# Transposed y and second-pair input by VectorE block transposes and a DMA round trip, with weights laid out by columns

**Profiler page.** The page is one execution under the profiler, slowest core; times in us unless marked ns, Lnnn a source line. Parts: engine busy times, 40 slices in busy tenths (PEclk is TensorE's granted clock), DMA queues, the critical chain, the costliest instruction groups (busy, mean ns, idle before and its releaser), DMA issues.

```text
span 535.2 us, 15990 instructions; the slowest of 8 cores (532.6 to 535.2 us)
## 1 busy us (share of the span) xinstructions
PE 521.1 (97%) x5160; PEld 483.8 (90%) x5160; DVE 465.7 (87%) x1268; ACT 476.2 (89%) x1765; POOL 298.4 (56%) x482
## 2 busy tenths in 40 slices
PE   8999999999999999999999999999999999999993
PEld 8989989999999999999999999999999999998772
DVE  3576898989989999989999899898989889899986
ACT  4666899998899999999998999998899799999893
POOL 0035637574565576665655655667565528577652
PEclk9999999999999999999999999999999999999997
DMA  7985012220211210102101010001100111000001
GB/s 194 229 255 135 2 33 76 76 61 3 61 47 31 59 33 21 34 29 61 32 31 32 18 31 18 32 32 32 31 18 16 33 32 33 16 19 15 19 32 61
DMA packets 19266, 27.06 MB, mean 51 GB/s; under 512 B 3504, under 2 KB 18736, under 8 KB 19184
## 3 DMA queue, kind: packets, MB, share of 16 engines
q1 hardware_dynamic: 19184, 26.03, 17.4%
HBM read 19.44 MB, written 6.29 MB: 48 GB/s over the span
## 4 chain that ended last, share of the span: by engine, by line
PE 86%; DMA 5%; ACT 5%; issue 1%; DVE 1%; SPq 1%; POOL 1%; POOLq 0%; ACTq 0%; DVEq 0%
PE W L601 12%; PE W L602 12%; PE W L603 12%; PE W L764 7%; PE W L592 5%; PE W L594 5%; PE W L593 5%; PE S L682 5%; PE W L778 4%; PE W L703 4%; PE W L754 4%; PE S L689 4%; DMA xT<-in_xT 3%; ACT L L909 2%; PE W L721 2%; PE W L788 2%
## 5 line engine op out<-in xcount | busy, mean ns | idle before, releaser
L909 ACT ACTIVATE L<-W,mG 128x128 f32<-128x128 f32 x384 | 141.3, 418 | 2.7 <-DVE mG L1089 2.1
L1185 POOL TENSOR_TENSOR pT<-pT,rT 128x384 f32<-128x384 f32 x64 | 53.6, 855 | 99.6 <-DVE rT L1007 99.5
L909 ACT ACTIVATION_READ_ACCUMULATOR L<-W,mG 128x1 f32 x384 | 98.0, 259 | 0.0
L1080 DVE COPY_PREDICATED_SCALAR W<-nota,masked 128x512 f32 x96 | 70.9, 744 | 11.0 <-ACT W L898 10.5
L1201 POOL TENSOR_TENSOR hw<-th,rows 128x768 f32<-128x768 f32 x32 | 59.1, 1845 | 37.7 <-ACT th L893 37.0
L860 ACT ACTIVATE pT<-S,mT 128x128 f32<-128x128 f32 x192 | 69.5, 404 | 1.0 <-DVE mT L1000 0.8
L1089 DVE TENSOR_REDUCE mG<-W 128x4 f32<-128x512 f32 x96 | 65.1, 681 | 1.1
L917 ACT ACTIVATE ptG<-W 128x512 f32<-128x512 f32 x96 | 59.6, 638 | 5.5 <-PE W L764 5.2
L898 ACT ACTIVATE W<-W 128x512 f32<-128x512 f32 x96 | 57.2, 619 | 1.1 <-PE W L754 0.8
L764 PE MATMUL W<-ident,L 128*128 128x128 f32 x384 | 57.1, 274 | 0.8 <-ACT L L909 0.5
L1000 DVE CUSTOM_DVE_ANT_0 S<-S,nota 128x128 f32<-128x128 f32 x192 | 49.9, 316 | 1.7 <-PE S L682 1.6
(11 more groups left out here) (167 smaller groups left out, 1877.7 us busy)
## 6 DMA issues: line engine op xcount, KB each, us to landing
x<-in_x SPq DMA_DIRECT2D x16, 192.0 KB, 3.5
mid<-tail SPq DMA_DIRECT2D x16, 192.0 KB, 2.4
x<-mid SPq DMA_DIRECT2D x16, 192.0 KB, 2.6
out<-tail SPq DMA_DIRECT2D x16, 192.0 KB, 2.0
xT<-in_xT SPq DMA_DIRECT2D x13, 192.0 KB, 3.5
ws<-in_L_gnn_Wq SPq DMA_DIRECT2D x6, 192.0 KB, 5.6
ws<-in_L_gnn_Wk SPq DMA_DIRECT2D x6, 192.0 KB, 6.2
ws<-in_L_gnn_Wv SPq DMA_DIRECT2D x6, 192.0 KB, 7.0
```

Of the source, the lines that this page charges most:

```text
L909: done = av(L[:, v % NL, a, :], bank[f"logits{t}", v][:, i * 128:(i + 1) * 128], ACT.Exp, bias=mG[:, v % NG, a:a + 1], accum_out=lG[:, v % ...
L1080: vec.copy_predicated(four(bank[f"logits{t}", v][:, :]), nota[:, v % GRAPHS, :].unsqueeze(1).to_broadcast([128, GB, 128]), masked[:, :].un ...
```

**Timings so far.**

| what | value |
|---|---|
| time, median of 3 runs | 537.19 us (536.55 to 537.85) |
| the profiled execution | 537.1 us, span 535.2 us |
| TensorE (PE) matmul busy | 521.1 us, 97% of the span |
| ScalarE (ACT) busy | 476.2 us, 89% |
| VectorE (DVE) busy | 465.7 us, 87% |
| GpSimd (POOL) busy | 298.4 us, 56% |
| DMA share of 16 engines, first queue | 17.4% |
| share of the chain that ended last | PE 86%, DMA 5%, ACT 5% |

**Task.**

```python
def attention(x, Wq, bq, Wk, bk, Wv, bv, Wf, bf, adj):       # 6 heads of 64
    q, k, v = _heads(x @ Wq + bq), _heads(x @ Wk + bk), _heads(x @ Wv + bv)
    scores = einsum('bhqd,bhkd->bhqk', q, k) / sqrt(64)
    probs = softmax(scores + where(adj, 0.0, -9e15)[:, None], axis=-1)
    return merge(einsum('bhqk,bhkd->bhqd', probs, v)) @ Wf + bf

def gat(y, adj, W, b, w_src, w_dst, H_w, H_b):               # 12 heads of 32
    h = einsum('bnd,ade->bane', y, W)
    th = tanh(h)
    attn = th @ w_src + swapaxes(th @ w_dst, 2, 3)
    attn = softmax(where(adj, leaky(attn, 0.2), -999.0), axis=-1)
    out = elu(merge(einsum('banm,bame->bane', attn, h) + b))
    gate = sigmoid(y @ H_w.T + H_b)
    return gate * out + (1.0 - gate) * y

y = layernorm(x + attention(x, ...)); x = layernorm(y + gat(y, ...))   # layers 0 and 1
y = layernorm(x + attention(x, ...)); x = layernorm(y + gat(y, ...))   # layers 2 and 3
```

**Change tried.** The y of units 0 to 28 is no longer transposed by TensorE. VectorE transposes it in 32x32 blocks (`y_blocks`), one DMA writes the block form to a DRAM tensor and a second one brings it back with the blocks in their places, in runs of 96 elements. The output of units 0 to 15 takes the same way (`x_blocks`, `turn_x`, `load_x_T`) to be the transposed input of the second pair. The features then stand in another order in the k-tiles, and the host arranges the rows of the weights that meet them accordingly. The last three y are written a second time in that order and transposed by TensorE as before. ScalarE takes the high part from SBUF. The low part is made by GpSimd for y of units 0 to 28 and for x of units 4 to 31. Weight pieces are columns (all k-tiles of 128 output features) in place of k-tiles, so that the first projection waits for one piece at a time, and there are two staging buffers in place of three. The warming groups of TensorE number 53 in place of 56, 21 of them ahead of the first projection in place of 25. The lists of steps of all engines are ordered anew.

```diff
-WSLOTS, NSTAGE, BANKS = 8, 3, 6
+WSLOTS, NSTAGE, BANKS = 8, 2, 6
+LATE, EARLY = UNITS - 3, 4
...
+        y_low = lambda v: (g_yTl, v + 1) if v < LATE else (d_yTl, v - LATE + 1)
+        x_low = lambda v: (d_xTl, v + 1) if v < EARLY else (g_xTl, v - EARLY + 1)
+        blocks_T = lambda ap: ap.rearrange("(q r) (b n) -> (r b) q n", q=4, b=4)
+        by_q = lambda ap: ap.rearrange("p (q n) -> p q n", q=4)
+        by_t = lambda ap: ap.rearrange("p (q t c) -> p t q c", q=4, t=KT)
+        nodes = lambda ap: ap.rearrange("p t (q c) -> p t q c", q=4)
...
             def load_x_T(v):
 
                 if v >= NXT:
-                    sp.wait_ge(d_xTl, v - (NXS if v >= NTAIL + NXS else NXT) + 1)
-                dma(x_T_tile(v), I["xT"][v]).then_inc(s_xT[v % NXT], 16)
+                    sp.wait_ge(*x_low(v - (NXS if v >= NTAIL + NXS else NXT)))
+                if half(v):
+                    sp.wait_ge(s_xb, 16 * (v - GRAPHS + 1))
+                    dma(by_q(xT[:, (v - NTAIL) % NXS, :]), blocks_T(x_turned[v - GRAPHS])).then_inc(s_xT[v % NXT], 16)
+                else:
+                    dma(x_T_tile(v), I["xT"][v]).then_inc(s_xT[v % NXT], 16)
+
+            def turn_x(v):
+                sp.wait_ge(d_xb, v + 1)
+                dma(x_turned[v], xb[:, :]).then_inc(s_xb, 16)
+
+            def turn_y(v):
+                sp.wait_ge(d_yb, v + 1)
+                dma(y_turned[v], yb[:, :]).then_inc(s_yb, 16)
+
+            def load_y_T(v):
+                sp.wait_ge(s_yb, 16 * (v + 1))
+                if v > 0:
+                    sp.wait_ge(g_yTl, v)
+                dma(by_q(yT[:, :]), blocks_T(y_turned[v])).then_inc(s_yT, 16)
...
-            def x_T(v):
-                if v == GRAPHS:
-                    pe.wait_ge(s_ident, 16)
-                pe.wait_ge(s_x[v % NX], 16 * (v // NX + 1))
-                if ("x_T", v) in freed:
-                    pe.wait_ge(*freed["x_T", v])
-                ps = bank["x_T", v]
-                for t in range(KT):
-                    done = tr(ps[:, t * 128:(t + 1) * 128], x[:, v % NX, t * 128:(t + 1) * 128], ident[:, :])
-                done.then_inc(p_xT, 1)
-
             def q_T_01(v):
-                pe.wait_ge(d_xTl, v + 1)
-                if v % GRAPHS < 2:
-                    weights_in(6 * half(v) + 1)
+                pe.wait_ge(*x_low(v))
...
                 for f in range(2):
+                    if v % GRAPHS < 2:
+                        pe.wait_ge(d_wl[f], 6 * half(v) + 1)
                     done = pair_T(ps[:, f * 256:(f + 1) * 256], Wq, v, f)
...
             def y_T(v):
-                pe.wait_ge(d_y, v + 1)
+                pe.wait_ge(d_yb, v + 1)
...
-                    done = tr(ps[:, t * 128:(t + 1) * 128], y[:, v % NY, t * 128:(t + 1) * 128], ident[:, :])
+                    done = tr(ps[:, t * 128:(t + 1) * 128], yb[:, t * 128:(t + 1) * 128], ident[:, :])
...
             def y_T_high(v):
-                act.wait_ge(p_yT, v + 1)
...
-                av(yTh[:, v % NYT, :, :], t3(bank["y_T", v]), ACT.Copy).then_inc(a_yTh, 1)
+                if v < LATE:
+                    act.wait_ge(s_yT, 16 * (v + 1))
+                else:
+                    act.wait_ge(p_yT, v - LATE + 1)
+                if v < LATE:
+                    av(nodes(yTh[:, v % NYT, :, :]), by_t(yT[:, :]), ACT.Copy).then_inc(a_yTh, 1)
+                else:
+                    av(yTh[:, v % NYT, :, :], t3(bank["y_T", v]), ACT.Copy).then_inc(a_yTh, 1)
...
+            def y_blocks(v):
+                dve.wait_ge(d_y, v + 1)
+                if v > 0:
+                    dve.wait_ge(s_yb, 16 * v)
+                vec.transpose(yb[:, :], y[:, v % NY, :]).then_inc(d_yb, 1)
...
+            def x_blocks(v):
+                dve.wait_ge(d_res, v + 1)
+                if v > 0:
+                    dve.wait_ge(s_xb, 16 * v)
+                vec.transpose(xb[:, :], tail[:, v % NTAIL, :]).then_inc(d_xb, 1)
...
+            def x_T_low(v):
+                pool.wait_ge(a_xTh, v + 1)
+                s = v % NXT
+                if half(v):
+                    g.tensor_tensor(nodes(xTl[:, :, s, :]), by_t(xT[:, (v - NTAIL) % NXS, :]), nodes(xTh[:, :, s, :]), ALU.subtract).then_inc(g_xTl, 1)
+                else:
+                    g.tensor_tensor(xTl[:, :, s, :], x_T_tile(v), xTh[:, :, s, :], ALU.subtract).then_inc(g_xTl, 1)
+
+            def y_T_low(v):
+                pool.wait_ge(a_yTh, v + 1)
+                g.tensor_tensor(nodes(yTl[:, v % NYT, :, :]), by_t(yT[:, :]), nodes(yTh[:, v % NYT, :, :]), ALU.subtract).then_inc(g_yTl, 1)
...
+            if name.endswith(("gnn_W", "H_w")) or name in ("L2_gnn_Wq", "L2_gnn_Wk", "L2_gnn_Wv"):
+                a = a.reshape(4, KT, 32, D).transpose(1, 2, 0, 3)
+            a = a.reshape(KT, 128, KT, 128).transpose(1, 2, 0, 3)
```

More of the change, by code:

```diff
@@ new lines @@
+k_T_01@17:0 h_proj@13:1 probs_T1@15 gat_probs_T0@11:2 qk_T_2@17:0 gate_proj@13:4 scores@16 context@15:0
+weighted_T@11:1 src_dst@13:2 v_proj@17:5 gat_probs_T0@12:3 o_back@11:2 logits2@13:4 logits0@13:0 out_proj@15:1
+probs_T1@16 probs_T0@16 gat_probs_T2@12:3 gat_probs_T1@12:5 scores@17 h_proj@14:5 gate_proj@14:3 weighted_T@12:2
+context@16:4 logits1@13:3 gat_probs_T2@13:2 v_proj@18:5 src_dst@14:0 gat_probs_T0@13:4 q_T_01@19:2 k_T_01@19:1
+o_back@12:2 probs_T1@17 logits1@14:4 logits2@14:0 logits0@14:5 gat_probs_T1@13:3 probs_T0@17 qk_T_2@19:1 out_proj@16:2
@@ new lines @@
+context@26:3 scores@27 gate_proj@24:4 q_T_01@29:5 gat_probs_T2@23:0 gat_probs_T1@23:3 src_dst@24:4 o_back@22:1
+gat_probs_T0@23:2 out_proj@26:4 h_proj@25:0 probs_T1@27 logits2@24:5 logits1@24:2 logits0@24:1 probs_T0@27 qk_T_2@29:3
+k_T_01@29:0 weighted_T@23:5 context@27:3 scores@28 src_dst@25:2 gat_probs_T2@24:5 o_back@23:4 gate_proj@25:0
+v_proj@29:5 gat_probs_T0@24:3 logits2@25:1 gat_probs_T1@24:0 out_proj@27:2 probs_T0@28 logits0@25:5 logits1@25:0
+probs_T1@28 h_proj@26:4 gate_proj@26:3 scores@29 context@28:1 weighted_T@24:2 gat_probs_T2@25:0 v_proj@30:3
@@ new lines @@
+weight_high1@2 weight_high0@2 weight_high2@2 q_out_01@1 x_T_high@2 k_out_01@1 qk_out_2@1 weight_high2@3 x_T_high@3
+weight_high1@3 att_exp0@0 att_exp1@0 weight_high1@4 weight_high0@3 weight_high0@4 weight_high2@4 x_T_high@4
+probs_T_out0@0 probs_T_out1@0 q_out_01@3 x_T_high@5 k_out_01@3 weight_high1@5 qk_out_2@3 context_high@0 att_exp0@1
+weight_high2@5 att_exp1@1 weight_high1@6 x_T_high@6 weight_high0@5 probs_T_out1@1 qk_out_2@5 probs_T_out0@1
+weight_high2@6 x_T_high@7 q_out_01@5 context_high@1 att_exp1@2 att_exp0@2 y_T_high@0 probs_T_out1@2 probs_T_out0@2
@@ new lines @@
+gat_exp1@3 weighted_T_out@2 att_exp0@7 k_out_01@9 context_high@6 att_exp1@7 elu_exp@2 gat_exp2@3 gat_exp3@3 leaky1@4
+gat_probs_T_out2@3 leaky2@4 leaky0@4 gat_probs_T_out0@3 probs_T_out0@7 gate_tanh@4 y_T_high@5 gat_probs_T_out1@3
+gat_exp4@4 gat_exp2@4 probs_T_out1@7 gat_exp3@4 gat_exp5@4 h_tanh@5 gat_exp0@4 gat_exp1@4 context_high@7
+weighted_T_out@3 x_T_high@12 gat_probs_T_out0@4 att_exp0@8 att_exp1@8 gat_probs_T_out1@4 q_out_01@11 elu_exp@3
+gat_probs_T_out2@4 leaky2@5 y_T_high@6 x_T_high@13 weighted_T_out@4 leaky0@5 gat_exp4@5 gat_exp5@5 qk_out_2@11
@@ new lines @@
+h_tanh@8 gat_probs_T_out1@6 leaky1@7 probs_T_out0@10 probs_T_out1@10 gat_probs_T_out2@7 qk_out_2@13 gat_exp2@7
+gat_exp3@7 x_T_high@15 weighted_T_out@6 gate_tanh@7 att_exp1@11 context_high@10 att_exp0@11 gate_tanh@8 k_out_01@13
+gat_probs_T_out0@7 elu_exp@6 leaky0@8 leaky2@8 gat_probs_T_out1@7 probs_T_out0@11 gat_exp0@8 y_T_high@9 leaky1@8
+gat_exp1@8 weighted_T_out@7 gat_exp4@8 probs_T_out1@11 gat_exp5@8 h_tanh@9 gat_exp2@8 gat_exp3@8 elu_exp@7
+gat_probs_T_out0@8 gat_probs_T_out1@8 gat_probs_T_out2@8 q_out_01@15 context_high@11 att_exp1@12 y_T_high@10
@@ new lines @@
+att_exp0@12 qk_out_2@15 gate_tanh@9 leaky0@9 leaky2@9 weight_high1@8 leaky1@9 weighted_T_out@8 x_T_high@16 h_tanh@10
+gat_exp0@9 gat_exp2@9 gat_exp3@9 gat_exp1@9 probs_T_out1@12 probs_T_out0@12 gat_exp4@9 gat_exp5@9 elu_exp@8
+gat_probs_T_out1@9 gat_probs_T_out0@9 context_high@12 weight_high0@8 gat_probs_T_out2@9 leaky1@10 leaky2@10 leaky0@10
+y_T_high@11 weight_high2@8 att_exp1@13 att_exp0@13 gate_tanh@10 gat_exp4@10 gat_exp5@10 h_tanh@11 gat_exp2@10
+gat_exp3@10 gat_exp0@10 gat_exp1@10 k_out_01@15 probs_T_out0@13 probs_T_out1@13 weight_high0@9 x_T_high@17
@@ new lines @@
+probs_T_out1@15 weight_high2@10 probs_T_out0@15 gat_exp2@12 qk_out_2@17 weight_high1@10 gat_exp0@12
+gat_probs_T_out0@11 gat_exp3@12 gat_exp1@12 att_exp0@16 context_high@15 weighted_T_out@11 att_exp1@16
+gat_probs_T_out0@12 leaky2@13 y_T_high@14 leaky0@13 elu_exp@11 gate_tanh@12 probs_T_out1@16 probs_T_out0@16
+gat_probs_T_out1@12 x_T_high@20 gat_probs_T_out2@12 x_T_high@21 gat_exp4@13 gat_exp0@13 h_tanh@14 gat_exp5@13
+gat_exp1@13 weighted_T_out@12 gate_tanh@13 context_high@16 leaky1@13 gat_probs_T_out2@13 att_exp1@17 weight_high2@11
@@ new lines @@
+gat_exp2@15 context_high@18 h_tanh@16 weighted_T_out@14 gat_exp3@15 att_exp0@19 gat_exp0@15 y_T_high@17 q_out_01@21
```

(114 more changed lines are left out.)

631 lines of the change are left out of this document (266 added, 365 removed).

**Predicted.** TensorE was taken as the bound, with ScalarE and VectorE close behind. From 537.2 us, 10 us for transposes and 1 us at the start were subtracted, giving 526 us, range 518 to 537 us.

**After the run.** The edit cost 1.2% of the run time.

| | before | after |
|---|---|---|
| time, median | 537.19 us (536.55 to 537.85) | 543.56 us (542.44 to 543.98) |
| ratio, 95% interval | | 1.0122 [1.0104, 1.0139] |
| profiled execution, slowest core | 535.2 us | 542.2 us |
| TensorE busy | 521.1 us | 515.9 us |
| VectorE / ScalarE busy | 465.7 / 476.2 us | 467.4 / 473.7 us |

The kernel became 1.2% slower, 6.4 us.

The account below looks back on a forecast made before the run.

Parts of the forecast that it names:

- TensorE is the bound, and 45 groups of transposes at 0.34 us leave it: From 60 to 480 us TensorE is busy 419.76 of 420 us; removing 45 transpose groups saves 15.3 us, all on the path.
- Costs on the other engines: VectorE swaps 31 us of low parts for 25 us of block transposes, ending lighter; GpSimd can hold 58 us more.
- The longer way of y is covered, as a unit comes only every 16 us and the orders interleave units: For each y, two added DMAs of 2.4 to 2.6 us, more with short runs, are covered by the 16 us between units.
- The start gains 1 us: At the start, loading weights by columns can bring the first projection, at 10.17 us, about 1 us forward.
- The tail stays as it is: At the kernel's end, the change was forecast to leave the time as it was.
- Two thirds of the saving come through in the middle: From 60 to 480 us, 10 of the 15.3 us are gained, as ScalarE's 394 us would be 97% of the stretch.
- The strongest way to the other side: Longer way of y starves TensorE about 0.6 us in each of 32 units, 19 us, giving 541 us; slower had chance 0.13.

**Why the prediction was wrong.**

The main cause: the change took 15.6 us of work off TensorE, but TensorE then waited 22 us more, which made the kernel 6.4 us slower (543.56 against 537.19 us) where 11 us less were forecast. The largest part of that waiting that was isolated is the way of y through DRAM: with the transposed tile loaded ahead from the input, so that nothing waits for y's round trip while all its instructions and DMAs stay, the kernel took 536.36 us, 7.2 us less. Two smaller parts came with the change: a second, rearranging write of the last three y (3.3 us) and two staging buffers for weights in place of three (2.0 us, 1.6 us by the ratios, with intervals that overlap a little). With these three edits made at once the kernel took 533.05 us, 3.5 us faster than the one before on the same chip. So these three account for the sign, and for 10 of the 22 us; about 12 us stay open.

- **TensorE is the bound, and 45 groups of transposes at 0.34 us leave it.** Right. 15.3 us were forecast; the starts of its matmuls give 15.6 us, about 0.8 us of it warming matmuls that the change also took away.
- **Costs on the other engines.** Right for the single instructions. A block transpose was estimated at 0.55 us and had a median of 0.57 us; the subtraction on GpSimd takes 1.02 us, and GpSimd held the work, 303.62 of 420 us in the middle. VectorE did not end lighter, as forecast: 467.4 us busy against 465.7 us. The Trainium skill, page "VectorE: DVE Perf Modes", section "The three transpose paths", says that VectorE transposes only within blocks of 32 x 32. The way that this kernel takes fits that: two DMAs put the blocks in their places. With the low part of y made by VectorE again the kernel took 547.66 us, 4.1 us more than with the change as it stands, so GpSimd's slower subtraction is not the main cause.
- **The longer way of y is covered, as a unit comes only every 16 us and the orders interleave units.** This step failed. The interval between units says how many trips fit, not how long a chain can grow before the fixed orders stall on it. Unit 0 took 10.3 us from y to ScalarE's copy, against 1.65 us before; the median of the later units was 8.0 us against 2.7 us. The forecast trip was 2.4 plus 2.6 us; the medians were 2.0 and 3.0 us, but this first one, beside the weight loads, took 2.93 and 5.95 us. Loading the first two units' tiles ahead, with the other 27 left on the way, took 3.5 of the 7.2 us back. The rest is spread: from 80 to 461 us TensorE made up 3.1 us on the kernel before, and 7.4 us with the way removed.
- **The orders were part of that step.** With the tile loaded ahead, ScalarE did not wait for it, yet the copy still came 5.3 us after y in unit 0 (mean of the cores) and 7.6 us in the later ones. The new lists lay the long way down as a distance, whether it is needed or not. The 7.2 us price only the waiting on top of it, at most; what the distance itself costs was not measured.
- **The price of one trip.** The Trainium skill, page "DMA: Bandwidth & Descriptors", section "Anatomy of one DMA — SWDGE (gpsimd) path", gives about 2.0 us fixed plus bytes over 436 GB/s, for DMAs issued by GpSimd. For 192 KB an estimate by it is 2.5 us. Here, issued by SyncE, the medians lie around that at 2.0 and 3.0 us; the 5.95 us at the start lies far above it.
- **The way of x.** The same trip for the second pair's input was no trouble: ScalarE waited 0.4 us for it, once, in the whole kernel on the slowest core. From x in block form to its use there were 65 us or more.
- **The start gains 1 us.** This failed. The first projection did start earlier, at 8.50 in place of 10.17 us, but by 58 us TensorE was 4.6 us behind the kernel before, counted by the same share of the matmuls that both have. Of that the first trips made about 2 us and two staging buffers about 1 us (lag at 58 us: 4.6, 2.6 with the first two tiles ahead, 3.8 with three buffers). Another part is the new order: ScalarE has the copy of a weight piece ahead of half the exponentials of unit 1 and waits 3.4 us for its load, and TensorE stands idle for 2.3 us behind it. This gap, 2.0 us in the mean of the cores, was 1.9 us with all three edits.
- **The clock.** In 7 of 8 cores the granted clock also stood at its lower level, 1.2 GHz, for 3.4 us between 38 and 59 us, twice on the slowest, each time after TensorE had stood idle for 1.5 to 3.0 us; before, none had this ahead of the end. One such stretch costs 1.7 us of work, but the core without one still had a span of 540.8 us, so it is an addition, not the cause. It still came in 3 of 8 cores with all y ahead and in 5 of 8 with the three edits.
- **The tail stays as it is.** Failed. The last three y are written twice, 0.96 us for the rearranging write and 0.65 us for the plain one, and TensorE's transposes start after both. Without the rearranging write the kernel took 540.23 us, 3.3 us less.
- **Two thirds of the saving come through in the middle.** Mis-sized even without the trip: 7.4 of about 13 us, and 3.1 us as the change stands.
- **The strongest way to the other side.** TensorE starved by the longer way for 19 us, against 15.3 us saved, would have given 541 us. The time came near that partly by luck: the waiting grew by 22 us, but waiting for the way of y makes at most 7.2 us of it, half of that in two units, and the rest comes from the end, from staging, and from what stays open.

What stays open: 533.05 us with the three edits is 12 us above what the saved work alone would give on that chip (536.54 less 15.6 us). About 2 us of it are the gap behind the weight piece at the start, which is in the order of the steps. For the rest, ScalarE had 397 of 420 us to do in the middle and TensorE waits in many small pieces. Whether the new order or ScalarE and VectorE close behind sets these was argued and not separated: the new order with TensorE's transposes put back was not run, nor the new transposes with the copy of y moved forward.

**What to carry to other kernels.**

In this kernel, taking work off the engine that bounds it did not pay: the chain put in its place was longer than the distance between its steps had been, the new orders have that distance stretched, and the engine waited all the same. Read that distance from the trace as the time from producer to consumer of the tile in question (here 2.7 us, 1.65 us in the first unit), not from the interval between units. Look at the first and the last units by themselves: here a DMA round trip landed among the start's loads, and a workaround for the last units lay on the tail. Loading the tile ahead from other data is a cheap experiment that gives an upper bound, in the given order of the steps, for the price of waiting for a latency, with all the work kept; look in its trace, too, whether the steps move together once nothing holds them apart.

**What the runs showed of the hardware.**

- A VectorE write of 128x384 f32 in a rearranged order took 0.96 us where the plain one of the same operation took 0.65 us; the block transpose took 0.57 us.
- A DMA of 192 KB in runs of 384 bytes from DRAM had a median of 3.0 us for y and 3.5 us for x, against 2.8 us for the whole rows of `x<-mid` in the same kernel. The first for y took 5.95 us (slowest core), with the DMA engines 74% busy.
- After TensorE had been idle for 2.3 us from 35.7 us on the slowest core, the granted clock fell from its higher to its lower level, from 2.4 to 1.2 GHz, for 3.4 us; a stretch of its trace, in which the mean clock was 0.57:

```profile
38.00:42.00 4.00, 3.69 (x18) 3.29 (x19) 2.63 (x7) 2.91 (x8) 2.24 (x4) 0.57 0.80 231
```
